# A two-layer transformer kernel with a routed expert stage: expert rows scattered per slot to the output, in place of one gather after the last slot

**Profiler page.** One profiled execution on the slowest core, in us unless ns is written; L12 is line 12 of the kernel. 1 busy time (PEld: TensorE's weight loads), 2 busy tenths in 40 slices (PEclk: granted clock), 3 DMA queues, 4 the chain that ended last, 5 costly groups with the idle time before them and its releaser, 6 DMA issues.

```text
span 1106.8 us, 16534 instructions
## 1 busy us (share of the span) xinstructions
PE 982.0 (89%) x5743; PEld 675.1 (61%) x5744; DVE 549.4 (50%) x1423; ACT 374.3 (34%) x673; POOL 186.2 (17%) x169
## 2 busy tenths in 40 slices
PE   6779998999899986989899899988999999999980
PEld 4245574557455644858777677776876556566650
DVE  2663647464746443534745755564564452322334
ACT  2245313531442252324534543552463211111110
POOL 3041100110020000013203402401420032000015
PEclk9889899999999997989999999999999999999995
DMA  7971800270045004100000000000031911111105
GB/s 215 202 227 26 90 2 1 32 81 1 1 54 60 1 2 152 76 11 1 1 1 1 19 0 0 19 0 0 0 134 45 389 57 52 39 47 47 47 30 152
DMA packets 45122, 64.03 MB, mean 58 GB/s; under 512 B 7206, under 2 KB 37802, under 8 KB 44566
## 3 DMA queue, kind: packets, MB, share of 16 engines
q1 hardware_dynamic: 42444, 56.31, 21.4%
q0 software_dynamic: 2640, 7.21, 2.0%
HBM read 38.90 MB, written 11.83 MB: 46 GB/s over the span
## 4 chain that ended last, share of the span: by engine, by line
PE 72%; DVE 12%; issue 6%; ACT 5%; POOL 2%; DMA 1%; DVEq 0%; SPq 0%; POOLq 0%; ACTq 0%
PE ps L1284 14%; PE ps L1569 9%; PE ps L1297 8%; PE ps L1743 7%; PE ps L1659 5%; PE ps L1760 4%; PE ps L1358 3%; PE ps L1377 3%; DVE arena L899 3%; PE ps L1557 2%; PE ps L1624 2%; PE ps L1401 2%; PE ps L1257 2%; PE ps L1336 2%; ACT arena L686 1%
## 5 line engine op out<-in xcount | busy, mean ns | idle before, releaser
L899 DVE TENSOR_REDUCE arena<-ps 128x1 f32<-128x512 f32 (+3 forms) x256 | 119.8, 489 | 52.6 <-PE ps L1360 46.6
L1569 PE MATMUL ps<-arena_parts,gates_bc_parts 128*128 128x512 f32 x384 | 109.6, 407 | 4.3 <-DVE arena L1024 3.8
L602 ACT ACTIVATE arena<-ps 128x1280 f32<-128x1280 f32 x64 | 77.5, 1236 | 96.6 <-PE ps L1403 96.1
L509 POOL TENSOR_TENSOR rnorm<-ssq,minus_half 128x8 f32<-128x8 f32 x32 | 52.7, 1646 | 245.0 <-DVE ssq L1017 245.0
L1358 PE MATMUL ps<-arena 99*128 99x512 bf16 (+3 forms) x256 | 81.1, 326 | 13.9 <-DVE arena L899 9.5
L1284 PE MATMUL ps<-arena_parts,gates_bc_parts 128*128 128x512 f32 x256 | 86.6, 428 | 2.3 <-ACT arena_parts L559 1.9
L808 DVE SCALAR_TENSOR_TENSOR utmp<-ps,gates_bc 128x256 f32<-128x256 f32 x64 | 27.0, 422 | 118.5 <-PE ps L1659 57.2
L1569 PEld LDWEIGHTS ps<-arena_parts,gates_bc_parts 128*128 128x128 f32 x384 | 69.8, 189 | 24.9 <-DVE arena L1024 9.3
L1743 PE MATMUL ps<-arena,gates_bc 128*128 x184 | 82.9, 593 | 0.5 <-ACT gates_bc L757 0.5
L1401 PE MATMUL ps<-arena 102*128 102x512 bf16 (+3 forms) x256 | 66.3, 305 | 7.5 <-DMA arena<-arena 4.6
L1014 DVE TENSOR_REDUCE ssq<-arena 128x8 f32<-128x1024 f32 x32 | 39.0, 1219 | 56.0 <-ACT arena L686 55.5
(11 more groups left out here) (200 smaller groups left out, 1903.8 us busy)
## 6 DMA issues: line engine op xcount, KB each, us to landing
arena<-arena SPq DMA_DIRECT2D x96, 128.0 KB, 6.3
arena<-in_gu SPq DMA_DIRECT2D x8, 1024.0 KB, 13.9
WA<-in_dn SPq DMA_DIRECT2D x8, 512.0 KB, 12.2
routed_rows<-arena SPq DMA_DIRECT2D x23, 128.0 KB, 2.8
gates_bc<-routed_rows SPq DMA_DIRECT2D x23, 128.0 KB, 2.0
routed_out<-gates_bc POOLq DMA_DIRECT2D x23, 128.0 KB, 2.0
x_all<-in_x SPq DMA_DIRECT2D x4, 512.0 KB, 8.3
arena<-in_wkv SPq DMA_DIRECT2D x1, 2048.0 KB
```

Of the source, the lines that this page charges most:

```text
L509: gp.tensor_tensor(rnorm[:, u % 2, :], ssq[:, u % 2, :], minus_half[:, :], ALU.pow)\
L602: ac.activation(probs[:, h % 8, :], banks(3 * (h % 2), 3)[:, 0:KM], ACT.Exp, scale=float(D0) ** -0.5).then_inc(s["a_exp"], 1)
L899: v.reduce_max(rowmax[:, h:h + 1, qt], ps[:, banks_of[u % len(banks_of)], 0:(qt + 1) * P], AX_X)\
L1569: last = mm(ps[:, bank + half, :], h[:, c, t * P:(t + 1) * P], w[:, c, col + half * 512:col + half * 512 + 512], start=(i == 0), stop=(i = ...
```

**Timings so far.**

| | before |
|---|---|
| median of 3 runs (lowest to highest) | 1108.25 us (1105.48 to 1109.41) |
| the profiled execution's own time, its span | 1108.69 us, 1106.8 us |
| mean granted TensorE clock | 0.967 |
| busy: TensorE, VectorE, ScalarE, GpSimd | 982.0 (89%), 549.4 (50%), 374.3 (34%), 186.2 us (17%) |
| chain that ended last | PE 72%, DVE 12%, issue 6%, ACT 5%, POOL 2%, DMA 1% |

**Task.**

```python
logits = x @ router_w.T                                   # x: 2048 rows x 256; 8 experts
top_vals, top_idx = jax.lax.top_k(logits, 1)              # one expert for each row
scores = sigmoid(scatter of top_vals into -inf)           # 2048 x 8, one non-zero in each row
xr = x[None, :, :] * scores.T[:, :, None]
gate_up = jnp.einsum('eth,ehf->etf', xr, gate_up_proj)
gate, up = jnp.split(gate_up, 2, axis=-1)
routed = jnp.einsum('etf,efh->eth', up * silu(gate), down_proj)
shared = silu(x @ shared_gate_w) * (x @ shared_up_w) @ shared_down_w
...
x = x + gb * (shared + routed.sum(axis=0))                # gb: one row of 256 for each batch
```

**Change tried.** The table `routed_out`, the gather after the last slot and the tile-wise stores are gone. Each row of `routed_rows` is two words longer and carries its token number and the number of its gate row; the filled-up rows carry a number beyond all bounds. These numbers are loaded for all slots by one DMA (`ids`). x with the shared part added is stored to DRAM for each batch (`x_kept`), as soon as that batch is done. For every slot GpSimd gathers the 128 gate rows and the 128 rows of x that belong to its tokens, four slots ahead (the first four before the slots' loop), and VectorE forms 4 * y * gate + x in two operations in place of one copy. GpSimd then scatters the slot's rows to the output; rows beyond the bound are not written. VectorE computes the token and gate-row numbers in eight small operations in the routing step. The loads of slots 0 and 1 no longer wait for the end of TensorE's work on the shared part, and loops over slots on VectorE and GpSimd are unrolled.

```diff
@@ -48,18 +48,16 @@
-GATHERS = (0, 5, 10, 14, TILES)
-def gather_group(t):
-    return max(g for g in range(4) if GATHERS[g] <= t)
+ROW = E + 2
+BACK = 4
+NO_TOKEN = 1 << 20
...
             ident_d, identb_d, maskq_d, maskk_d, maskw_d, before_d, kaug_d, thr_d, iota_d, incl_d, w8_d, out_d):
-    rows_d = nc.dram_tensor("routed_rows", (SLOTS * P, E), F32).ap()
-    yrows_d = nc.dram_tensor("routed_out", (SLOTS * P, E), F32).ap()
+    rows_d = nc.dram_tensor("routed_rows", (SLOTS * P, ROW), F32).ap()
+    x2_d = nc.dram_tensor("x_kept", (B * S, E), F32).ap()
     mod_rows_d = nc.dram_tensor("mod_rows_kept", (1, 16 * E), F32).ap()
@@ -189,14 +187,17 @@
         gTs = ar(o, 2048).rearrange("p (f n) -> p f n", f=4); o += 2048
-        xr_all = ar(o, 4096); o += 4096
+        xr_all = ar(o, TILES * ROW); o += TILES * ROW
+        xr_of = xr_all.rearrange("p (t e) -> p t e", e=ROW)
+        xr_ids = xr_all.bitcast(I32).rearrange("p (t e) -> p t e", e=ROW)
         assert o <= 14336
...
         actT = ar(2048, 1024).rearrange("p (j f n) -> p j f n", j=2, f=4)
-        yg = h_all.rearrange("p (t e) -> p t e", t=TILES)
+        xg, gg = (ar(3072 + BACK * E * i, BACK * E).rearrange("p (j e) -> p j e", j=BACK) for i in range(2))
+        ids = ar(13440, SLOTS * 2).bitcast(I32)
@@ -222,10 +223,10 @@
         old = gates_bc[:, 0:8, :].rearrange("p k e -> p (k e)")
-        xs = old[:, 0:512].rearrange("p (j e) -> p j e", j=2)
-        xsT = old[:, 512:1024].rearrange("p (j c n) -> p j c n", j=2, c=KE)
+        xs = old[:, 0:516].rearrange("p (j e) -> p j e", j=2)
+        xsT = old[:, 516:1028].rearrange("p (j c n) -> p j c n", j=2, c=KE)
         lrows = old[0:NEXP, 1024:1536]
-        ys = old[:, 1024:1536].rearrange("p (j e) -> p j e", j=2)
+        ys = old[:, 1028:1540].rearrange("p (j e) -> p j e", j=2)
         wg1 = sb("wg1", [P, KE, H1])
@@ -304,7 +306,9 @@
         x_rows = x_d.rearrange("b (t p) e -> p b t e", p=P)
-        out_rows = out_d.rearrange("b (t p) e -> p (b t) e", p=P)
+        out_rows = out_d.rearrange("b n e -> (b n) e")
+        x2_rows = x2_d.rearrange("(b t p) e -> p b t e", p=P, b=B)
+        gate_rows_d = mod_rows_d.rearrange("a (k e) -> (a k) e", e=E)
@@ -406,22 +410,34 @@
+            def keep(b, done):
+                sp.wait_ge(s["d_x"], 1 + NT * done)
+                sp.dma_start(x2_rows[:, b], x_all[:, b * NT * E:(b + 1) * NT * E].rearrange("p (t e) -> p t e", e=E))\
+                    .then_inc(s["x_kept"], 16)
+            def rows_in(slot, j):
+                sp.dma_start(xs[:, j, :], rows_d[bass.ds(slot * P, P), :]).then_inc(s[f"m_in{j}"], 16)
+            keep(B - 2, 1)
             sp.wait_ge(s["r_scatter"], 16 * TILES)
-            def rows_in(slot, j):
-                sp.wait_ge(s["m_xT"], slot + 1)
-                sp.dma_start(xs[:, j, :], rows_d[bass.ds(slot * P, P), :]).then_inc(s[f"m_in{j}"], 16)
-            for slot in range(3):
-                rows_in(slot, slot % 2)
+            rows_in(0, 0)
+            rows_in(1, 1)
+            sp.dma_start(ids.rearrange("p (n c) -> p n c", c=2),
+                         rows_d.bitcast(I32).rearrange("(n p) e -> p n e", p=P)[:, :, E:ROW]).then_inc(s["in_ids"], 16)
+            keep(B - 1, 2)
+            for b in range(B - 2):
+                keep(b, b + 3)
+                if b == B - 4:
+                    sp.wait_ge(s["m_xT"], 1)
+                    rows_in(2, 0)
             with sp.Fori(0, SLOT_PAIRS) as i:
+                sp.wait_ge(s["m_xT"], 2 * i + 2)
                 rows_in(2 * i + 3, 1)
+                sp.wait_ge(s["m_xT"], 2 * i + 3)
                 rows_in(2 * i + 4, 0)
-            for t in range(TILES):
-                sp.wait_ge(s["f_x"], t + 1)
-                sp.dma_start(out_rows[:, t], x_all[:, t * E:(t + 1) * E]).then_inc(s["f_out"], 16)
-            sp.wait_ge(s["f_out"], 16 * TILES)
+            sp.wait_ge(s["m_out0"], 16 * (SLOTS // 2 + 1))
+            sp.wait_ge(s["m_out1"], 16 * (SLOTS // 2))
@@ -523,25 +540,39 @@
                 gp.indirect_dma_start(rows_d, bass.IndirectOffsetOnAxis(ap=pos_i[:, t:t + 1], axis=0),
-                                      xr_all[:, t * E:(t + 1) * E], None).then_inc(s["r_scatter"], 16)
-            def rows_out(slot, j):
+                                      xr_all[:, t * ROW:(t + 1) * ROW], None).then_inc(s["r_scatter"], 16)
+            def row_back(slot, dst, table, at, last):
+                gp.indirect_dma_start(dst[:, slot % BACK, :], None, table,
+                                      bass.IndirectOffsetOnAxis(ap=ids[:, 2 * slot + at:2 * slot + at + 1], axis=0),
+                                      bounds_check=last, oob_is_err=False).then_inc(s[f"m_back{slot % BACK}"], 16)
+            def gates_back(slot):
+                row_back(slot, gg, gate_rows_d, 1, 15)
+            def x_back(slot):
+                row_back(slot, xg, x2_d, 0, B * S - 1)
+            def rows_out(slot):
                 pool.wait_ge(s["m_y"], slot + 1)
-                gp.dma_start(yrows_d[bass.ds(slot * P, P), :], ys[:, j, :]).then_inc(s[f"m_out{j}"], 16)
-            with pool.Fori(0, SLOT_PAIRS + 1) as i:
-                rows_out(2 * i, 0)
-                rows_out(2 * i + 1, 1)
-            rows_out(SLOTS - 1, 0)
-            pool.wait_ge(s["r_scatter"], 16 * TILES)
-            pool.wait_ge(s["m_out0"], 16 * (SLOTS // 2 + 1))
-            pool.wait_ge(s["m_out1"], 16 * (SLOTS // 2))
-            for t in range(TILES):
-                gp.indirect_dma_start(yg[:, t, :], None, yrows_d,
-                                      bass.IndirectOffsetOnAxis(ap=pos_i[:, t:t + 1], axis=0))\
-                    .then_inc(s[f"m_gather{gather_group(t)}"], 16)
+                gp.indirect_dma_start(out_rows, bass.IndirectOffsetOnAxis(ap=ids[:, 2 * slot:2 * slot + 1], axis=0),
+                                      ys[:, slot % 2, :], None, bounds_check=B * S - 1, oob_is_err=False)\
+                    .then_inc(s[f"m_out{slot % 2}"], 16)
+            pool.wait_ge(s["in_ids"], 16)
+            pool.wait_ge(s["d_hT"], KE * (B - 2))
+            for slot in range(BACK):
+                gates_back(slot)
+            pool.wait_ge(s["x_kept"], 16 * B)
+            for slot in range(BACK):
+                x_back(slot)
+            for slot in range(SLOTS):
+                rows_out(slot)
+                if slot + BACK < SLOTS:
+                    gates_back(slot + BACK)
+                    x_back(slot + BACK)
@@ -753,7 +784,7 @@
             def xT_out(slot, j):
-                act.wait_ge(s["m_xT"], slot + 3)
+                act.wait_ge(s["m_xT"], slot + 1)
                 ac.copy(xsT[:, j, :, :].rearrange("p c n -> p (c n)"), ps[:, 0, 0:E]).then_inc(s["m_xTe"], 1)
@@ -1172,6 +1203,7 @@
                 then(v.tensor_scalar(r_base, r_base, float(P), None, ALU.mult))
+                then(v.tensor_copy(r_pid, ps[:, 0, (TILES + 1) * NEXP:(TILES + 1) * NEXP + 1]))
                 then(v.tensor_tensor(r_eq, rank[:, 0:TILES, :], over_t(r_base), ALU.add))
@@ -1182,6 +1214,11 @@
                 then(v.tensor_copy(slot_e[:, :], r_f))
+                then(v.tensor_scalar(r_tok, r_thr[:, 0, :], r_pid, None, ALU.add))
+                for b in range(B):
+                    then(v.memset(r_row[:, b * NT:(b + 1) * NT], float(2 * b + 1)))
+                then(v.tensor_copy(xr_ids[:, :, E:E + 1], r_tok.unsqueeze(2)))
+                then(v.tensor_copy(xr_ids[:, :, E + 1:ROW], r_row.unsqueeze(2)))
@@ -1195,7 +1232,7 @@
             for t in range(TILES):
-                v.tensor_scalar(xr_all[:, t * E:(t + 1) * E], h_all[:, t * E:(t + 1) * E], score[:, t:t + 1], None,
+                v.tensor_scalar(xr_of[:, t, 0:E], h_all[:, t * E:(t + 1) * E], score[:, t:t + 1], None,
                                 ALU.mult).then_inc(s["r_xr"], 1)
@@ -1212,38 +1249,28 @@
-            def y_out(slot, j, stored):
+            def y_out(slot, j):
+                n = slot % BACK
                 dve.wait_ge(s["m_d"], slot + 1)
-                if stored is not None:
-                    dve.wait_ge(s[f"m_out{j}"], stored)
-                v.tensor_copy(ys[:, j, :], ps[:, 6 + j, 0:E]).then_inc(s["m_y"], 1)
+                if slot >= 2:
+                    dve.wait_ge(s[f"m_out{j}"], 16 * (slot // 2))
+                dve.wait_ge(s[f"m_back{n}"], 32 * (slot // BACK + 1))
+                v.scalar_tensor_tensor(out=ys[:, j, :], in0=ps[:, 6 + j, 0:E], scalar=4.0, in1=gg[:, n, :],
+                                       op0=ALU.mult, op1=ALU.mult).then_inc(s["m_y0"], 1)
+                dve.wait_ge(s["m_y0"], slot + 1)
+                v.tensor_tensor(ys[:, j, :], ys[:, j, :], xg[:, n, :], ALU.add).then_inc(s["m_y"], 1)
-            def pair(i, stored):
-                act_out(2 * i + 2, 0)
-                actT_out(2 * i + 1, 1)
-                y_out(2 * i, 0, stored)
-                act_out(2 * i + 3, 1)
-                actT_out(2 * i + 2, 0)
-                y_out(2 * i + 1, 1, stored)
-            pair(0, None)
```

(35 more changed lines are left out.)

**After the run.** New time over old: 0.9821, so faster.

The median is 1087.76 us (4 runs, 1086.23 to 1088.90) against 1107.92 us for the kernel before (a fourth run beside the three of above): a ratio of 0.9821, with a 95% interval of 0.9802 to 0.9840. That is 20 us less. The profiled execution took 1088.9 us, with a span of 1087.0 us and a mean granted TensorE clock of 0.976 (0.967 before).

The account below looks back on a forecast made before the run. TensorE was taken to bind at 5.82 us a slot, unchanged. The 30.4 us tail gives way to about 5, so 25 us less, with 1 to 2 us allowed for a stall: 1084 us, range 1079 to 1097.

Parts of the forecast that it names:

- the tail behind the last product: From the last product's copy at 1076.36 us to the span's end at 1106.8: 30.4 us, to be replaced by about 5.
- a stall at the start: Before the first product's use: row numbers, x stores and eight gathers might be late, 1 to 2 us likeliest, 12 at worst.
- What bounds the stage: Last stage, slots' loop: TensorE binds, the same line returns after 5.82 us, and the change leaves that loop as it is.
- the loop has room: Slots' loop: three added indirect DMAs take GpSimd 3.8 of 5.82 us, VectorE takes 0.42 us more; neither binds.
- a bounded DMA of 3.07 us: Strongest way to slower: 69 such DMAs hold GpSimd 232 us from 945, time near 1180 us; chance of slower 0.05.
- the new end: After the last product: two VectorE operations, hand-over, one scatter until landed and an end, together about 5 us.
- 0.3 to hand over: After the last product's VectorE operations: about 0.3 us to hand over before the indirect scatter.
- 0.5 for the end: After the last scatter has landed: an end of some 0.5 us closes the span.

**Why the prediction was right: the tail behind the last product went away, and a drain of GpSimd gave part of it back.**

The forecast was 1084 us, within 1079 to 1097: 25 us less for the tail behind the last product, and 1 to 2 us more for a stall at the start. Measured were 1087.76 us.

The main cause is the tail. Before, 30.4 us passed between the last product's copy (1076.36 us) and the end of the span (1106.8): a store to the table, 16 gathers on GpSimd, 16 gated sums, and the output stores. After, 9.9 us pass between the start of the last product's sum (1077.10) and the end (1087.0), and that sum stands 0.7 us later. 20.5 - 0.7 = 19.8 us is the difference of the two spans, and the medians differ by 20.2.

- **What bounds the stage.** TensorE was forecast to bind with 5.82 us a slot, untouched by the change. It does: 5.82 us in both traces, and also in a kernel that left out all gathers of the loop.
- **What the old tail was made of.** The prediction took it whole, 30.4 us. With the 16 gathers left out of the kernel before, the tail was 17.6 us (one execution): the gathers were worth 12.8 us, and the store, VectorE's sums (12.8 us) and the output stores the rest. A faster gather alone would not have brought the 20 us; it took the sums and stores into the loop as well.
- **That the loop has room.** Three indirect DMAs of 1.0 us with 0.3 us between them were put at 3.8 us of a slot's 5.82, and a bounded DMA of 3.07 us was named as the way to a slower kernel. The bounded ones took 0.98 to 1.04 us, and the first slot's sum came at 955.96 us, 0.2 us later than the copy before; the stall of 1 to 2 us that was allowed for did not come. The room is there only because the gathers run ahead: with them one slot ahead in place of four the chain went through scatter, gathers, a landing of 2.76 us and the sums, 7.25 us a slot, and the kernel took 1124.7 us, slower than before the change.
- **The term that was mis-sized: the new end.** It was put at 5 us: two operations of 0.42, 0.3 to hand over, a scatter that lands 2.4 to 2.7 us after its issue, and 0.5 for the end. These terms add up to 4.0 to 4.3 us; 5 comes out only if the scatter's own 0.96 us is counted beside its landing time, which holds it already. From the last sum's start at 1077.10 to SyncE's release at 1080.9 it is 3.8 us, of which the hand-over to GpSimd took 0.8 (1077.98 to 1078.78) and not 0.3. The 0.5 us for the end is what failed: from the release to the end of the span it took 6.1 us, since GpSimd closes with a drain that ended at 1086.79, 5.9 us after the landing of the last scatter. In the kernel before that drain ended at 1104.9, hidden behind the last output stores. The last sum also started 0.7 us later than the last copy did in the kernel before, after a wait for an earlier scatter to free its buffer, which the forecast did not have. That the time still came within 4 us of the forecast is in part luck: the stall that did not come and the 0.7 to 1 us too much in the sum went against the missing 5.6 us.
- **Why that drain is long.** Its end moves by some 0.08 us for each DMA that GpSimd has issued since its drain before: in kernels with 47, 83, 85 and 101 such DMAs it ended 3.9, 6.9, 7.0 and 8.3 us after the last one's row. With three drains put where GpSimd had time, and the same 85 DMAs, the closing one ended with the last landing, and the kernel took 1081.74 us (0.9767 of before, 0.9750 to 0.9783) in place of 1087.76 (0.9821). So 25 us less is what a kernel gets that pays this backlog early (25.6 us measured); the kernel as changed gets 20. What the drain does for each DMA no row tells, nor whether it goes by their number or by that of their rows, as each was given 128.

The Trainium skill's page "Perfetto Trace Analysis" (section "DMA Instruction — SWDGE (GPSIMD)") says that the profile ends the row of a DMA issued by GpSimd when the last descriptor is written and not when the data have moved. The trace agrees: the last scatter's row ends at 1079.76 us, and it lands at 1080.9.

**What to carry to other kernels.**

When a stage ends with a pass that reorders all results, ask whether each piece can go to its place as soon as it is made: the price is then paid in the slack of other engines, if what it reads is fetched far enough ahead (here four slots ahead were free of charge, and one slot ahead made the span 36 us longer). Moving work to GpSimd's DMAs also moves the end: look where each engine's closing drain ends in the trace, since one that was hidden may set the end once the tail before it is gone. Three drains in the middle, where GpSimd had time to spare, took 6 us off here.

**What was not expected of the hardware.**

GpSimd's closing drain grows with the number of its DMAs since the drain before, by some 0.08 us each (47 to 101 DMAs: 3.9 to 8.3 us after the last one's row). And the load of the row numbers, 2,944 pieces of 8 bytes in one DMA, from which a stall was feared, landed 3.5 us after its issue.
